# Softmax row sums in four column tiles, a buffer wait moved, and the copy of turned keys and queries moved to ScalarE

## The edit

Row sums: the matrix of ones is used 32 columns wide. Of a head's 512 sums, columns 0 to 255 go to one tile of 32 partitions and columns 256 to 511 to the next, at the same 256 columns of the bank; with two heads there are four tiles, made by six matmuls instead of four. VectorE's first transpose has 256 columns instead of 512, and eight reciprocals of 32 partitions each write the results where the one wrote them, each value to two groups of partitions. The copy `operands` moves from VectorE (after the sums of a step's second head) to ScalarE (after the step's last exponentials). In the projection phase ScalarE's wait for the cleared key buffer (`k_cleared`) moves from its start to the first `place_parts`, and GpSimd clears that buffer in two parts later on, around its second power.

```diff
--- before.py
+++ after.py
@@ -595,8 +595,10 @@
                     last.then_inc(S["v_out"], 1)
 
             act.sem_inc(S["sig_used"], 1)
-            act.wait_ge(S["k_cleared"], 1)
+
             def place_parts(b):
+                if b == 0:
+                    act.wait_ge(S["k_cleared"], 1)
                 act.wait_ge(S["k_parts"], b + 1)
                 for dst, own, where in ((qs, 0, ((0, 3, 4), (12, 2, 4), (20, 1, 4))),
                                         (ks, J * DK, ((4, 3, 8), (8, 2, 8), (0, 1, 4)))):
@@ -657,11 +659,6 @@
             ge.memset(halves[:, 0:1], -0.5)
             pool.drain()
             power_pool(pool, range(TT), 0)
-            ge.memset(ks.rearrange("p s n -> p (s n)"), 0.0)
-            pool.drain()
-            ge.memset(ks.rearrange("p s (q n) -> p (s q) n", n=SLOT)[:, :, 27:30], 1.0)
-            pool.drain().then_inc(S["k_cleared"], 1)
-            power_pool(pool, range(TT, NT), 1)
             ge.memset(blank[:, :, :].rearrange("p c w -> p (c w)"), 0.0)
             ge.memset(counts[:, 0, :], 0.0)
             pool.wait_ge(S["x_loaded"], 2 * 16)
@@ -669,6 +666,12 @@
             ge.tensor_copy(blank[:, :, D].bitcast(I32), rowno[:, 2 * NT:2 * NT + CW]).then_inc(S["zero_set"], 1)
             ge.tensor_scalar(eoff[:, :], tileno[:, 0:E], float(REG), -1.0, ALU.mult, ALU.add)
             pool.drain()
+            ge.memset(ks[:, 0:STEPS // 2, :].rearrange("p s n -> p (s n)"), 0.0)
+            power_pool(pool, range(TT, NT), 1)
+            ge.memset(ks[:, STEPS // 2:STEPS, :].rearrange("p s n -> p (s n)"), 0.0)
+            pool.drain()
+            ge.memset(ks.rearrange("p s (q n) -> p (s q) n", n=SLOT)[:, :, 27:30], 1.0)
+            pool.drain().then_inc(S["k_cleared"], 1)
             pool.wait_ge(S["loads_v"], 2 * 16)
 
             for t in range(TT):
@@ -828,12 +831,14 @@
             pe.wait_ge(S["all_summed"], HG * s + 2 * p + 2)
             if 2 * s + p > 0:
                 pe.wait_ge(S["den_used"], 2 * s + p)
-            for n in range(2):
+            for n in range(3):
                 for i in range(2):
                     g = 2 * p + i
-                    at, src = ((0, probs[:, g, 0:P]), (P, first_two[:, g, :]))[n]
-                    last = te.matmul(DNB[DV * i:DV * (i + 1), at:at + src.shape[1]], ones[:, 0:DV], src,
-                                     start=(n == 0), stop=(n == 1))
+                    half, at, src = ((0, 0, probs[:, g, 0:P]), (1, 0, first_two[:, g, P:3 * P]),
+                                     (0, P, first_two[:, g, 0:P]))[n]
+                    row = DV * i + 32 * half
+                    last = te.matmul(DNB[row:row + 32, at:at + src.shape[1]], ones[:, 0:32], src,
+                                     start=(n < 2), stop=(n > 0))
             last.then_inc(S["denned"], 1)
 
         def project(pe, te, s, p):
@@ -899,6 +904,14 @@
             se = nc.scalar
             act.sem_inc(S["expd"], 3)
 
+            def operands(s):
+                act.wait_ge(S["turned"], s + 1)
+                if s > 0:
+                    act.wait_ge(S["scored"], 12 * s)
+                se.activation(qkt[:, :, :].rearrange("p k t -> p (k t)"), TB, ACT.Copy).then_inc(S["operands"], 1)
+
+            operands(0)
+
             def exps(s, p, c):
                 if s > 0 and c == 0:
                     act.wait_ge(S["denned"], 2 * s + p - 1)
@@ -919,6 +932,8 @@
                     elif at == 1 and b > 1 and p == 0:
                         route_rows_act(act, 0, b - 2, (2,))
                     exps(s, p, 2)
+                    if p == 1 and s < STEPS - 1:
+                        operands(s + 1)
                     if at == 3 and b > 0 and p == 0:
                         route_scored_act(act, 0, b - 1, TURN_A)
                     elif at == 0 and b > 1 and p == 0:
@@ -971,13 +986,17 @@
 
         def attn_dve(dve):
             dve.sem_inc(S["normed"], 2)
-            turned_den, den_inv = oflat[:, 0:T], oflat[:, T:2 * T]
+            turned_den, den_inv = oflat[:, 0:T // 2], oflat[:, T:2 * T]
 
             def norm(s, p, first=False):
                 dve.wait_ge(S["denned"], 2 * s + p + 1)
-                ve.transpose(turned_den, DNB[:, :]).then_inc(S["den_used"], 1)
-                ve.drain()
-                ve.reciprocal(rec[:, :], turned_den.rearrange("p (j c) -> p j c", c=32)[:, :, 0])
+                ve.transpose(turned_den, DNB[:, 0:T // 2]).then_inc(S["den_used"], 1)
+                ve.drain()
+                n = T // 64
+                for q in range(4):
+                    own = turned_den[32 * q:32 * q + 32, :].rearrange("p (j c) -> p j c", c=32)[:, :, 0]
+                    for to in (q, q ^ 1):
+                        ve.reciprocal(rec[32 * to:32 * to + 32, n * (q % 2):n * (q % 2) + n], own)
                 ve.drain()
                 ve.transpose(den_inv.rearrange("p (j c) -> p j c", c=32),
                              rec[:, :].rearrange("p (j c) -> p j c", c=1).to_broadcast([P, T // 32, 32]))
@@ -1002,18 +1021,10 @@
                     .then_inc(S["added"], 1)
                 ve.drain()
 
-            def operands(s, first=False):
-                dve.wait_ge(S["turned"], s + 1)
-                if not first:
-                    dve.wait_ge(S["scored"], 12 * s)
-                ve.tensor_copy(qkt[:, :, :].rearrange("p k t -> p (k t)"), TB).then_inc(S["operands"], 1)
-
             def step(s):
                 b, g = s // NG, s % NG
                 sums(s, 0)
                 sums(s, 1)
-                if s < STEPS - 1:
-                    operands(s + 1)
                 norm(s, 0, s == 0)
                 sums(s, 2)
                 sums(s, 3)
@@ -1030,7 +1041,6 @@
                 elif b > 0 and g == 3:
                     route_slots_dve(0, b - 1)
 
-            operands(0, True)
             for s in range(STEPS):
                 step(s)
             add(B - 1)
```

## What the kernel has to compute

```python
def attention(x, W_q, W_k, W_v, W_nudge, chamber_bonus, W_out, simple_roots):
    # x is layernorm(x); b, t = 4, 512; 16 heads, 4 numbers per head of q and k, 64 of v
    Q = normalize((x @ W_q.T).reshape(b, t, 16, 4))
    K = normalize((x @ W_k.T).reshape(b, t, 16, 4))
    V = (x @ W_v.T).reshape(b, t, 16, 64)
    Qn = normalize(einsum('bthd,hde->bthe', Q, W_nudge))
    scores = einsum('bqhd,bkhd->bhqk', Qn, K) * 0.5 + k_bonus      # k_bonus: from K, one per key and head
    scores = where(causal, -inf, scores)
    attn = softmax(scores, axis=-1)
    return einsum('bhqk,bkhv->bqhv', attn, V).reshape(b, t, 1024) @ W_out.T
```

## Where the time went without the edit

| | before |
|---|---|
| median of 3 runs (lowest to highest) | 685.27 us (683.83 to 688.17) |
| the profiled execution's own time | 682.83 us |
| its span | 681.1 us |
| granted TensorE clock, mean | 0.932 |
| TensorE matmul busy | 564.7 us (83%) |
| VectorE busy | 426.1 us (63%) |
| ScalarE busy | 296.1 us (43%) |
| GpSimd busy | 370.1 us (54%) |

### Profiler output for the unedited kernel

The page is one execution under the profiler, slowest core; times in us unless marked ns, Lnnn a source line. Parts: engine busy times, 40 slices in busy tenths (PEclk is TensorE's granted clock), DMA queues, the critical chain, the costliest instruction groups (busy, mean ns, idle before and its releaser), DMA issues.

```text
span 681.1 us, 13977 instructions
## 1 busy us (share of the span) xinstructions
PE 564.7 (83%) x3882; PEld 357.6 (53%) x3883; DVE 426.1 (63%) x1244; ACT 296.1 (43%) x777; POOL 370.1 (54%) x567
## 2 busy tenths in 40 slices
PE   0778689999989889988859999988788978599990
PEld 0433233444444444445539888345445766398880
DVE  6478865778778878866545554365456666355543
ACT  1578434444536336441425555125424325155550
POOL 6377546767657776873444556322223466445560
PEclk9989898999989899997989999999979578899995
DMA  8999300000000000000112222400000011122226
GB/s 298 382 379 377 140 0 1 1 1 1 1 1 6 9 13 9 9 13 12 33 46 76 77 75 62 131 1 1 2 0 2 17 32 43 49 73 77 77 59 196
DMA packets 40357, 47.43 MB, mean 70 GB/s; under 512 B 4464, under 2 KB 27632, under 8 KB 40048
## 3 DMA queue, kind: packets, MB, share of 16 engines
q1 hardware_dynamic: 35696, 37.30, 16.7%
q0 software_dynamic: 4608, 9.48, 4.1%
HBM read 16.16 MB, written 30.60 MB: 69 GB/s over the span
## 4 chain that ended last, share of the span: by engine, by line
PE 49%; DVE 26%; issue 7%; POOL 5%; DVEq 4%; DMA 3%; ACT 2%; POOLq 1%; SPq 1%; ACTq 0%
PE bank L1295 13%; PE bank L1303 5%; PE bank L823 5%; PE bank L835 4%; POOL slot_rows L464 3%; PE bank L1661 3%; PE bank L845 2%; DVE first_two L995 2%; DVE o L982 2%; DVE ot L987 2%; PE bank L1287 2%; PE bank L811 2%; DVE o L978 2%; PE bank L1103 2%; PE bank L1674 1%
## 5 line engine op out<-in xcount | busy, mean ns | idle before, releaser
L907 ACT ACTIVATE probs<-bank 128x512 f32<-128x512 f32 (+1 forms) x192 | 88.6, 524 | 111.7 <-PE bank L811 111.6
L1216 POOL DMA_INDIRECT results<-big,homes x80 | 76.6, 958 | 76.3 <-ACT big L1358 75.7
L947 POOL TENSOR_SCALAR_AFFINE_SELECT probs<-probs 128x128 f32<-128x128 f32 (+1 forms) x192 | 68.4, 373 | 58.0 <-ACT probs L907 56.0
L1295 PE MATMUL bank<-big,probs 128*128 128x128 f32 x640 | 93.7, 291 | 1.5
L823 PE MATMUL bank<-probs,big 128*64 128x256 f32 (+3 forms) x512 | 90.3, 454 | 0.0
L1295 PEld LDWEIGHTS bank<-big,probs 128*128 128x128 f32 x640 | 80.6, 198 | 11.2 <-issue 5.7
L954 POOL TENSOR_TENSOR first_two<-probs 128x384 f32<-128x384 f32 x64 | 63.1, 1006 | 6.3 <-issue 6.3
L1350 ACT ACTIVATE big<-bank 128x256 f32<-128x256 f32 x80 | 30.7, 384 | 68.7 <-PE bank L1295 68.7
L1377 DVE COPY homes<-big 128x1 int32 (+1 forms) x80 | 12.3, 154 | 68.9 <-PE bank L1287 68.9
L1592 POOL TENSOR_SCALAR_AFFINE_SELECT big<-big 128x512 f32<-128x512 f32 x32 | 20.0, 648 | 56.1 <-ACT big L1780 56.0
L1303 PE MATMUL bank<-wfo,big 128*128 x320 | 48.7, 276 | 0.4 <-DVE big L1383 0.4
(11 more groups left out here) (239 smaller groups left out, 1136.6 us busy)
## 6 DMA issues: line engine op xcount, KB each, us to landing
slot_rows<-blank SPq DMA_DIRECT2D x2, 9804.0 KB, 43.5
big<-slot_rows SPq DMA_DIRECT2D x80, 64.5 KB
qks<-results SPq DMA_DIRECT2D x16, 256.0 KB, 4.5
wff<-in_ffn_in SPq DMA_DIRECT2D x1, 2304.0 KB, 12.2
results<-big,homes POOLq DMA_INDIRECT x80
wfo<-in_ffn_out SPq DMA_DIRECT2D x1, 1152.0 KB, 12.7
x<-in_x_in SPq DMA_DIRECT2D x4, 256.0 KB, 3.6
out<-x SPq DMA_DIRECT2D x4, 256.0 KB, 2.9
```

What stands on the lines that cost most here:

```text
L907: se.activation(probs[:, 2 * p + i, 512 * c:512 * c + WIDTH[c]], SB[(2 * c + i) % 3][:, 0:WIDTH[c]], ACT.Exp).then_inc(S["expd"], 1)
L947: last = ge.affine_select(out=blk, in_=blk, compare_op=ALU.is_ge, fill=0.0, base=0, pattern=[[0, n], [1, P]] if n > 1 else [[1, P]], chann ...
L1216: nc.gpsimd.indirect_dma_start(yg[f][:, :], bass.IndirectOffsetOnAxis(homes[:, j:j + 1], 0), ys[:, j % NB, :], None).then_inc(stored_y[j % ...
L1295: last = te.matmul(MID[k][:, c * P:(c + 1) * P], wst[:, k, c * P:(c + 1) * P], xT[:, k, :], start=True, stop=True)
```

## Measured

The edit cost 3.4% of the run time.

| | before | after |
|---|---|---|
| median (lowest to highest), 4 runs each | 684.67 us (683.83 to 688.17) | 709.13 us (704.96 to 712.22) |
| the profiled execution's own time, its span | 682.83 us, 681.1 us | 707.9 us, 706.1 us |
| VectorE busy | 426.1 us | 447.5 us |
| granted TensorE clock, mean | 0.932 | 0.907 |
| first exponential of attention starts at | 100.5 us | 96.7 us |

The change makes the kernel slower: ratio 1.034 (1.028 to 1.041), 24 us where 10 us less was forecast. Ratios are estimated from the executions in which the chip was not disturbed, and so can differ a little from the quotient of two medians. The table puts the loss into the attention steps: they take 28 us longer, the start gives 4 us back in this execution, and what follows takes the same time.

The account below looks back on a forecast made before the run. Bounds: the start's wait for GpSimd's clearing, and attention's loop of row sums and VectorE work. Start -6.5 us and attention -4 (net -0.15 a half, 32 halves, about -5, a little less) sum to about -10.5: 675 us, range 664 to 684.

Parts of the forecast that it names:

- The step that failed: Attention's half-step loop: one reciprocal of 0.25 us becomes eight taking about 0.75, +0.5 us a half.
- the one loop of 5.55 us: Attention half step: row sums, VectorE's norm, sums of the next half, row sums again; 5.55 us, 32 halves.
- Row sums in four column tiles of 256 columns: Attention loop on TensorE: 0.89 us would halve, but twelve weight loads for eight take some back: -0.3 us.
- The half transpose: Attention loop on VectorE: the first transpose of 0.72 us halves, -0.35 us a half.
- The moved wait: Start of the kernel: copies of the projections come about 7 us earlier, most of it reaching the end: -6.5 us.
- The copy on ScalarE: Attention steps: copy of 0.68 us leaves VectorE, takes about 1.0 us in ScalarE's idle time: effect 0.
- The way to the other side that was named: Attention: 150 ns reciprocals add 0.5 us a half, ScalarE's copy 0.5 a step; about 702 us, slower-by-over-1% chance 0.09.

## Afterwards

### Why the prediction was wrong

**The main cause.** Each half step of attention now has eight small reciprocals on VectorE where it had one, and they lie in the loop that sets the pace: row sums, norm, the next half's sums, row sums again. The one took 0.25 us and the eight take 1.65, and that is why the kernel takes 709.1 us in place of 684.7. When one reciprocal took the place of the eight and all else of the change stayed (the regrouping of values left out), the kernel took 665.8 us in place of 709.1. When the kernel before had its one reciprocal cut in eight, and nothing else, it took 716.1 us in place of 686.3. The eight reciprocals are the loss, both taken out of the kernel after and put into the kernel before.

**The step that failed.** The prediction named this loop and priced the eight reciprocals at 0.75 us, "+0.5" a half. It took the price from four operations in a row that lasted 0.38 us together. Those were layer norm aggregates over all 128 partitions, and each began about 0.1 us after the one before it, before that one had ended. The eight reciprocals each have 32 partitions, and from one to the next the partitions read or written change; they start 0.207 us apart, each after the end of the last. The term was +1.4 us and not +0.5. Put into the prediction's own sum, +1.4 - 0.35 - 0.3 is about +0.75 a half, 24 us over 32 halves, and with 6.5 us less for the start that gives about 703 us; the kernel took 709.1. The loop itself grew by 0.80 us, from 5.55 to 6.35.

Two things made the price too low. In the kernel before with its reciprocal cut in eight, those that stay in the same 32 partitions overlap and start 0.12 us apart, still more than the aggregates. Had all eight overlapped like that, they would have taken about 1.0 us (an estimate: seven starts of 0.12 and a last one of 0.19). The change of partitions makes up the rest, up to 1.65.

The prediction also took the one loop of 5.55 us for all 32 halves. In the halves next to it TensorE's own work was the longer (6.08 and 5.87 us), and away from the routing a half grew by 0.5 to 0.65 us, which over 32 would be 15 to 21 of the 28 us that attention grew. The rest is in halves of another kind, among them some in which TensorE waited over 3 us and was then granted a lower clock.

The Trainium skill (page "VectorE: DVE Perf Modes", section "Two Vector instructions with no wait between them") states that an instruction is held until all earlier ones have finished when it starts reading or writing in another group of 32 partitions than the last one did. By that rule each reciprocal of the change is held behind the one before it, and in the kernel before with its reciprocal cut in eight every second one is not. The traces agree: 0.207 us apart in the first, 0.27 us for a pair in the second.

**The gains in the loop.** Row sums in four column tiles of 256 columns: forecast -0.3 us a half. Like compared with like, that is what was measured: from 0.89 us to 0.56 where TensorE comes to them from other work (the 0.56 in the kernel with one reciprocal in place of eight), and from 1.08 to 0.70 where it has waited for VectorE. The half transpose: forecast -0.35, measured -0.27 (0.72 to 0.45 us). Both were right. They are worth having only while VectorE stays short: with one reciprocal in place of eight, attention took 206 us in place of 219, 0.4 us a half, and then TensorE's own work was the whole chain in the stretches without routing.

**The moved wait.** ScalarE's first scaling no longer waits for the cleared key buffer. Forecast -6.5 us. The profiled execution of the change showed 4 us at the first exponential, with its tokens landing 3 us late; other kernels with the same start had it 6 us earlier than before. The kernel before with this part alone took 677.5 us beside 686.3, ratio 0.984 (0.976 to 0.991). This step was right, and if anything too small. Why that kernel gained more than the 6 us of its start is open.

**The copy on ScalarE.** It was forecast to have no effect, and the kernel before with it alone took 685.1 us beside 686.3. It takes 1.03 us there, and TensorE sums and projects meanwhile.

**The way to the other side that was named.** The prediction put the slower case at 702 us: reciprocals of 150 ns each and a copy that holds back the scores by half a microsecond. The first half of it was what happened, with 207 ns each; the second did not happen. That sum does not come out either: it leaves out the gains of the row sums and the transpose, and with them the case gives about 696 us. It gave 9% to slower by over 1%, and the one row behind the price was too thin for so small a chance.

**What came on top.** The longer VectorE chain leaves TensorE idle, and a lower clock follows: after 5 us in which TensorE was busy for 1.77, the next 5 us were granted 0.58. Over attention the grant fell from 0.96 to 0.91. With the eight reciprocals out and all else of the change in it was 0.97, so that it is a consequence of them and no separate cause. How many of the 24 us it makes was not measured by itself.

### What to carry to other kernels

Price a row of small VectorE operations by a row of the same kind: here operations in a row that stayed in the same partitions overlapped (over all 128, or two over the same 32), and operations that hopped between groups of 32 partitions did not. A layout that halves a matmul and a transpose can cost more than both in the regrouping behind it, and here that regrouping stood in the loop that both engines wait on. When an operation count in a loop goes from one to eight, take the operation's own full duration times eight as the bad case and give that case its share of the chances. And before a loop's gain or loss is multiplied by its count, look whether the loop sets the pace each time; here TensorE's own work was as long in many of the 32 halves.

### What the runs showed of the hardware

- Reciprocals of 32 partitions by 8 last 190 to 200 ns in the kernel after, of 128 by 8 204 ns, and of 128 by 16 254 ns: about 6 ns a column on top of some 150 ns (an estimate from the last two). Fewer partitions save next to nothing.
- Eight reciprocals that change their group of 32 partitions each time start 0.207 us apart; two in a row in the same group start 0.12 us apart and take 0.27 us together.
- Small copies of 32 by 8 on VectorE, put in place of the eight reciprocals, last 158 ns at least and were stretched to 945 ns in some places. The eleven longest, 656 to 945 ns, each ran beside a GpSimd addition of 384 columns (1 us long) and ended about 20 ns after it. The reciprocals of the kernel after, in the same place of the loop, never went over 200 ns, though 143 of the 256 ran beside a GpSimd instruction. The Trainium skill (page "SBUF — State Buffer", section "SBUF: two separate sides") states that GpSimd and VectorE share a pair of ports which one of them holds for a whole instruction, and that a VectorE operation needs it in a two-port mode or with two inputs. That copies were stretched and reciprocals not fits it if the copies ran in such a mode and the reciprocals did not; no run here shows the modes or the ports themselves.
- ScalarE's copy of 1024 bf16 columns out of the matmul banks took 1.03 us, VectorE's 0.68.
- Twelve matmuls of 32 output columns in four tiles (six, each in two passes) took 0.56 us for what eight of 64 did in 0.89, both where TensorE came to them from other work.
